# Quantised attention: two layers in one pipeline of 64 items, with byte levels and byte keys

## The diff under test

Both layers become one pipeline of 64 items: one block, the same semaphores counted on, and the weights, scales and column numbers chosen by layer (`layer_of`). Two hardware loops of 24 steps cover steps 6 to 29 and 38 to 61. The levels of the probabilities are bytes in fp16 words whose high byte is zero, so the products with the zero level go, and the factor 2^-24 goes into the scales. Values are kept once, and one product per head remains. Keys are written by ScalarE as bytes (with 128 added) in fp16 words with a zero high byte, and are no longer converted. The bias is split once into three bf16 parts, and TensorE adds them with a product of a matrix of ones and these rows. The scaling of the reciprocal denominators moves from GpSimd to VectorE, and the probabilities are made one step later, out of four buffers in place of two. The order of the work within a step changes on all engines.

```diff
-LEVEL0 = 1024.0
+LEVEL = 2.0 ** -24
...
+def pipelines(eng, step, first, last, loops):
+    t = first
+    for loop_from, unroll, rounds in loops:
+        for u in range(t, loop_from):
+            step(u, u)
+        with eng.Fori(0, rounds) as j:
+            for u in range(unroll):
+                step(j * unroll + (loop_from + u), loop_from + u)
+        t = loop_from + unroll * rounds
+    for u in range(t, last):
+        step(u, u)
...
-        QKV = dict(q=slice(0, D), k=slice(D, 3 * D), v=slice(3 * D, 5 * D))
-        whole = [sb(f"whole{i}", [P, 5 * D], I8) for i in range(2)]
-        ints = [sb(f"ints{i}", [P, 5 * D], F16) for i in range(4)]
-        e = [sb(f"e{i}", [P, H, P]) for i in range(2)]
+        cT = [sb(f"cT{i}", [P, KD, P]) for i in range(2)]
+        NV = 1
+        QV = dict(q=slice(0, D), v=slice(D, D + NV * D))
+        whole = [sb(f"whole{i}", [P, (1 + NV) * D], I8) for i in range(2)]
+        ints = [sb(f"ints{i}", [P, (1 + NV) * D], F16) for i in range(4)]
+        kw = [sb(f"kw{i}", [P, KD, 2, P], F16) for i in range(2)]
+        kbyte = [x[:, :, :, :].rearrange("c m n t -> c (m n t)").bitcast(U8)
+                 .rearrange("c (m n t byte) -> c m n t byte", m=KD, n=2, byte=2) for x in kw]
+        e = [sb(f"e{i}", [P, H, P]) for i in range(4)]
-        zero_level = sb("zero_level", [P, P], F16)
...
+        ones = sb("ones", [P, P], BF16)
+        bias_rows = [sb(f"bias_rows{i}", [P, D], BF16) for i in range(len(layers))]
+        bias_part = [sb(f"bias_part{i}", [P, D], BF16) for i in range(3)]
+        bias_left = [sb(f"bias_left{i}", [P, D]) for i in range(2)]
...
+        FIRST, LAST = -2, N + 5
+        LOOPS = [(6 + layer * B, 4, 6) for layer in range(len(layers))]
...
+                    if n == 1:
                         dve.wait_ge(row_ready, 3 * b + 1)
                         dve.reciprocal(rows[p][:, 1, :], rows[p][:, 0, :]).then_inc(row_ready, 1)
+                    if n == 2:
+                        dve.wait_ge(row_ready, 3 * b + 2)
+                        dve.tensor_scalar(rows[p][:, 2, :], rows[p][:, 1, :], sc[:, 5:6], None,
+                                          ALU.mult).then_inc(row_ready, 1)
...
-                            wait_from(dve, y_ready, 2 * (b - 1))
-                        dve.tensor_tensor(e[p][:, 4 * g:4 * g + 4, :],
+                            wait_from(dve, y_ready, 2 * (b - 3))
+                        dve.tensor_tensor(e[(r - 1) % 4][:, 4 * g:4 * g + 4, :],
...
-                        dve.wait_ge(biased, b + 1)
...
-                normalised()
                 statistics()
                 row_max(0)
+                normalised()
                 row_max(1)
                 subtract(0)
+                subtract(1)
                 denominators(0)
+                row_max(2)
                 denominators(1)
-                subtract(1)
-                row_max(2)
+                denominators(2)
+                subtract(2)
                 row_max(3)
-                subtract(2)
                 subtract(3)
...
-                def probabilities():
-                    b = t - 2
-                    if live(b):
-                        p = r % 2
-                        pool.wait_ge(row_ready, 3 * b + 2)
-                        pool.tensor_tensor(rows[p][:, 2, :], rows[p][:, 1, :], sc[:, 5:6].to_broadcast([P, H]),
-                                           ALU.mult).then_inc(row_ready, 1)
+                def probabilities(n):
+                    b = t - 3
+                    if live(b, N):
+                        p = (r - 3) % 2
                         pool.wait_ge(row_ready, 3 * b + 3)
                         wait_from(pool, yT_done, 4 * (b - 1))
-                        for n in range(2):
-                            hs = slice(8 * n, 8 * n + 8)
-                            pool.tensor_tensor(y[p][:, hs, :], e[p][:, hs, :],
-                                               rows[p][:, 2, hs, None].to_broadcast([P, 8, P]),
-                                               ALU.mult).then_inc(y_ready, 1)
+                        hs = slice(8 * n, 8 * n + 8)
+                        pool.tensor_tensor(y[p][:, hs, :], e[(r - 3) % 4][:, hs, :],
+                                           rows[p][:, 2, hs, None].to_broadcast([P, 8, P]),
+                                           ALU.mult).then_inc(y_ready, 1)
...
-                def add_bias():
-                    b = t + 1
-                    if live(b):
-                        pool.wait_ge(xn_ready, b + 1)
-                        if isinstance(b, int) and b == 0:
-                            pool.wait_ge(sh.rows_in, 32)
-                        pool.tensor_tensor(x_of(b), x_of(b), row[:, bias, :], ALU.add).then_inc(biased, 1)
+                def bias_parts():
+                    if not isinstance(t, int) or t not in range(len(layers)):
+                        return
...
+                    pool.wait_ge(bias_ready, done + 9)
+                    pool.tensor_tensor(bias_rows[t][:, :], bias_rows[t][:, :], bias_part[2][:, :],
+                                       ALU.add).then_inc(bias_ready, 1)
+                probabilities(0)
+                bias_parts()
                 halves(0)
                 halves(1)
+                probabilities(1)
                 deviation()
-                add_bias()
-                probabilities()
...
-                        k = whole[p][:, QKV["k"]].rearrange("c (m n t) -> c m n t", m=KD, n=2)
+                        act.activation(whole[p][:, QV["q"]], bank_qk[:, 0:D], ACT.Copy,
+                                       scale=scs[layer_of(r, 0)][:, 0:1]).then_inc(q_whole, 1)
+                def key_bytes():
+                    b, p = t, r % 2
+                    if live(b, N):
+                        act.wait_ge(qk_done, b + 1)
+                        wait_from(act, scores_done, 4 * (b - 1))
                         for n in range(2):
-                            act.activation(k[:, :, n, :], bank_qk[:, D:2 * D].rearrange("c (m t) -> c m t", m=KD),
-                                           ACT.Copy, scale=sc[:, 6 + n:7 + n]).then_inc(qk_whole, 1)
+                            act.activation(kbyte[p][:, :, n, :, 0], bank_qk[:, D:2 * D].rearrange("c (m t) -> c m t", m=KD),
+                                           ACT.Copy, bias=128.0, scale=scs[layer_of(r, 0)][:, 6 + n:7 + n]).then_inc(k_bytes, 1)
-                        v = whole[p][:, QKV["v"]]
-                        for n in range(2):
+                        v = whole[p][:, QV["v"]]
+                        for n in range(NV):
                             act.activation(v[:, n * D:(n + 1) * D], bank_v[:, 0:D], ACT.Copy,
-                                           scale=sc[:, 8 + n:9 + n]).then_inc(v_whole, 1)
+                                           scale=scs[layer_of(r, 0)][:, 2:3]).then_inc(v_whole, 1)
...
                 levels(0)
-                whole_qk()
+                whole_q()
+                scaled_output()
+                turned_norm()
                 levels(1)
-                turned_norm()
-                scaled_output()
+                turned_output()
                 whole_v()
-                turned_output()
+                key_bytes()
+                floated_ints()
                 exponentials(0)
-                floated_ints()
                 levels(2)
                 levels(3)
                 exponentials(1)
...
+                    if isinstance(b, int) and b % B == 0 and b > 0:
+                        pe.wait_ge(*layer.weights_in)
...
-                    v = ints[r % 4][:, QKV["v"]]
-                    for n in range(2):
-                        pe.matmul(bank_o[:, 0:D], zero_level[:, :], v[:, n * D:(n + 1) * D], start=(n == 0), stop=False)
-                        for s in range(H):
-                            h = s % 4 // 2 * 8 + s // 4 * 2 + s % 2
-                            mm = pe.matmul(bank_o[:, h * DH:(h + 1) * DH], pT[p][:, s, :],
-                                           v[:, n * D + h * DH:n * D + (h + 1) * DH], start=False,
-                                           stop=(n == 1 and s == H - 1))
+                    v = ints[r % 4][:, QV["v"]]
+                    for s in range(H):
+                        h = s % 4 // 2 * 8 + s // 4 * 2 + s % 2
+                        mm = pe.matmul(bank_o[:, h * DH:(h + 1) * DH], pT[p][:, s, :], v[:, h * DH:(h + 1) * DH],
+                                       start=True, stop=True)
                     mm.then_inc(av_done, 1)
...
+                            pe.wait_ge(k_bytes, 2 * b + 2)
...
-                        qT, kT = ints[(r - 1) % 4][:, QKV["q"]], ints[(r - 1) % 4][:, QKV["k"]]
+                        qT, kT = ints[(r - 1) % 4][:, QV["q"]], kw[p][:, :, :, :].rearrange("c m n t -> c (m n t)")
...
+                        if isinstance(b, int) and b == 0:
+                            pe.wait_ge(bias_ready, 10 * len(layers))
```

(144 more changed lines are left out.)

115 lines of the change are left out of this document (56 added, 59 removed).

## The computation

```python
def _fq(x, delta, zp, n_bits):
    xi = _round_ste(x / delta) + zp
    xq = jnp.clip(xi, 0.0, 2.0 ** n_bits - 1.0)
    return (xq - zp) * delta

def _attn(x, ctx, wq, wk, wv, wo, bo, dq, dk, dv, dw):
    q, k, v = x @ wq, ctx @ wk, ctx @ wv     # then split into heads
    sim = einsum('bhid,bhjd->bhij', _fq(q, dq, 128.0, 8), _fq(k, dk, 128.0, 8)) * SCALE
    attn = softmax(sim, axis=-1)
    out = einsum('bhij,bhjd->bhid', _fq(attn, dw, 0.0, 8), _fq(v, dv, 128.0, 8))
    return out @ wo + bo                     # heads joined before wo

h1 = _ln(x, ln1_g, ln1_b)
x = _attn(h1, h1, ...) + x
h2 = _ln(x, ln2_g, ln2_b)
x = _attn(h2, context, ...) + x
```

## The kernel as it stood

| | before |
|---|---|
| time, median of 3 runs | 1603.04 us (1600.7 to 1603.56) |
| profiled execution, its own time | 1596.0 us |
| its span in the trace | 1594.2 us |
| PE busy | 1506.7 us (95%) |
| PEld busy | 1289.5 us (81%) |
| DVE busy | 1210.9 us (76%) |
| ACT busy | 982.6 us (62%) |
| POOL busy | 1019.4 us (64%) |
| mean granted TensorE clock | 0.972 |

### One profiled run, no edit

The page is one execution under the profiler, slowest core; times in us unless marked ns, Lnnn a source line. Parts: engine busy times, 40 slices in busy tenths (PEclk is TensorE's granted clock), DMA queues, the critical chain, the costliest instruction groups (busy, mean ns, idle before and its releaser), DMA issues. The chain is left out here.

```text
span 1594.2 us, 38327 instructions
## 1 busy us (share of the span) xinstructions
PE 1506.7 (95%) x13056; PEld 1289.5 (81%) x13056; DVE 1210.9 (76%) x2130; ACT 982.6 (62%) x1865; POOL 1019.4 (64%) x1108
## 2 busy tenths in 40 slices
PE   5999999879999997999999969999999999999996
PEld 4777777657777775999999958888888888888885
DVE  6999999579999995544444357788888888888884
ACT  4999999669999996444344324444444444444452
POOL 4988898559988884544444425566666666666664
PEclk9999999889999997999999979999999999999998
DMA  9000000000000000000000000000000000000000
GB/s 342 24 1 0 0 0 0 7 15 18 14 16 15 15 10 1 1 1 0 0 0 1 1 16 12 9 16 15 15 14 14 14 14 14 14 14 15 15 8 17
DMA packets 28877, 28.65 MB, mean 18 GB/s; under 512 B 6912, under 2 KB 27520, under 8 KB 28544
## 3 DMA queue, kind: packets, MB, share of 16 engines
q1 hardware_dynamic: 28800, 27.63, 5.5%
HBM read 23.42 MB, written 4.19 MB: 17 GB/s over the span
## 5 line engine op out<-in xcount | busy, mean ns | idle before, releaser
L1156 POOL TENSOR_TENSOR rot_roped<-rot_r 128x512 f32<-128x512 f32 x128 | 167.6, 1309 | 211.5 <-DVE rot_r L1066 211.4
L304 POOL TENSOR_TENSOR a_y<-a_e,a_rows 128x1024 f32<-128x1024 f32 x128 | 240.2, 1898 | 9.1 <-PE bank L514 4.6
L289 POOL TENSOR_TENSOR a_half<-a_e 128x512 f32<-128x512 f32 x128 | 163.3, 1293 | 19.7 <-ACT a_e L396 19.7
L226 DVE TENSOR_REDUCE a_mx<-bank 128x4 f32<-128x512 f32 x256 | 163.2, 676 | 16.3 <-PE bank L503 15.8
L514 PE MATMUL bank<-cst,a_y 128*128 128x128 f32 x1024 | 169.0, 290 | 0.5 <-POOL a_y L304 0.5
L236 DVE TENSOR_TENSOR a_e<-bank,a_mx 128x512 f32<-128x512 f32 x256 | 165.6, 668 | 0.0
L388 ACT ACTIVATE a_pT<-bank 128x512 uint8<-128x512 f32 x256 | 147.0, 605 | 16.1 <-PE bank L514 13.4
L514 PEld LDWEIGHTS bank<-cst,a_y 128*128 128x128 f32 x1024 | 116.3, 144 | 48.0 <-issue 40.8
L1173 POOL TENSOR_TENSOR rot_e<-rot_e,rot_rows 128x512 f32<-128x512 f32 x128 | 130.5, 1042 | 35.7 <-DVE rot_rows L1039 35.7
L74 PE MATMUL bank<-ff_h_high,ff_w_high 128*128 128x256 f32 x512 | 146.6, 286 | 6.4 <-DVE ff_h_low L670 6.4
L755 ACT ACTIVATE ff_gl<-bank,col 128x256 f32<-128x256 f32 x128 | 60.6, 474 | 144.9 <-PE bank L74 144.9
(11 more groups left out here) (149 smaller groups left out, 4634.8 us busy)
## 6 DMA issues: line engine op xcount, KB each, us to landing
a_cT<-in_ctxT SPq DMA_DIRECT2D x32, 128.0 KB, 2.0
rot_cT<-in_ctxT SPq DMA_DIRECT2D x32, 128.0 KB, 2.1
out<-rot_fin SPq DMA_DIRECT2D x32, 128.0 KB, 1.7
xs<-in_x SPq DMA_DIRECT2D x1, 3200.0 KB, 17.2
ff_w<-in_ff_w SPq DMA_DIRECT2D x1, 2048.0 KB, 11.7
ff_w<-in_ff_w SPq DMA_DIRECT2D x1, 1024.0 KB, 14.1
Wq<-in_Wq SPq DMA_DIRECT2D x1, 1024.0 KB, 15.4
Wk<-in_Wk SPq DMA_DIRECT2D x1, 1024.0 KB, 11.6
```

The costliest lines, as they stand in the source:

```text
L226: dve.tensor_reduce(mx[p][:, 4 * g:4 * g + 4], bank_s[g % 2][:, :].rearrange("q (h k) -> q h k", h=4), AX.X, ALU.max).then_inc(max_ready, 1)
L289: pool.tensor_tensor(half[:, hs, :], e[p][:, hs, 0:P // 2], e[p][:, hs, P // 2:P], ALU.add).then_inc(half_ready, 1)
L304: pool.tensor_tensor(y[p][:, hs, :], e[p][:, hs, :], rows[p][:, 2, hs, None].to_broadcast([P, 8, P]), ALU.mult).then_inc(y_ready, 1)
L1156: pool.tensor_tensor(roped[p][:, n % 2, half * BANK:(half + 1) * BANK], r1[n % 2][:, :], r2[n % 2][:, :], ALU.add).then_inc(rope_ready, 1)
```

## On the chip

Change in run time: -4.1%.

| | before | after |
|---|---|---|
| time, median | 1602.69 us (4 runs) | 1535.86 us (1534.15 to 1537.47, 4 runs) |
| ratio, 95% interval | 1 | 0.9585 (0.9568 to 0.9601) |
| span of the profiled execution | 1594.2 us | 1535.7 us |
| PE / DVE / ACT / POOL busy | 1506.7 / 1210.9 / 982.6 / 1019.4 us | 1468.2 / 1189.8 / 918.4 / 971.8 us |
| mean step of an item in steady state | 8.79 us | 8.19 us |

The steady step is read from the starts of the output projections: 52.99 to 290.34 us over 27 items before (8.79), 54.37 to 529.13 us over 58 items after (8.19). The last line of the table says where the attention layers end, and it tells their gain, 65.8 us, without the stages behind them. Those stages, whose code did not change, took 964.5 us in the profiled execution of before and 971.8 us in that after, so the spans differ by 58.5 us only.

A forecast was written before the change was run, and what follows sets the result against it. The prediction took TensorE, in order and fullest, to set the attention step, with ScalarE just behind. 1603 - 32 (step) - 26 (seam) + 3 (set-up) = 1548 us, range 1515 to 1582.

The forecast's parts named there:

- The sum, 1548 us: Whole kernel: 1603 us less 32 for the step and 26 for the seam, plus 3 for set-up.
- TensorE sets the step: Attention layers: TensorE, in order and fullest (198.2 of 200 us busy), sets the step; it loses about 0.4 us an item.
- 0.5 us an item: Attention step: from about 8.7 to 8.2 us an item, 32 us over 64 items.
- Later probabilities take waits from GpSimd: Attention step: making the probabilities later takes away waits for the denominators; no separate size given.
- The seam, 26 us: Between the two attention layers: draining and refilling cost 30 us, of which one pipeline should return about 26.
- The set-up, 3 us: Setting up bytes and bias parts costs some 3 us.
- The way to end slower: VectorE: new 16-column multiplication held 1.2 us, giving 9.5 us an item, about 1628 us; held unlikely, slower overall 0.06.
- milder loss: Attention step: a new circle from the turned output over keys and integers back to the scores, near 8.4 us.

## Review

### Why the time was right and the reason for the step was not

**The outcome and its cause.** The kernel went from 1602.69 to 1535.86 us. Two causes share the gain about equally. The first is the seam between the layers: with the two layers as separate pipelines again, the attention stage ended 29.6 us later and the kernel took 1558.74 us. The second is the step of an item, 8.79 us before and 8.19 after, over some 60 steps. The step fell because the new order opened the circle that had set it (a circle is a chain of work on several engines from one step back to the same place in the next), and because less work lies on TensorE and in the circle of TensorE and ScalarE that bound it now. Neither alone does it: all savings in the old order left the step at 9.03 us (1591.34 us in all), and the new order with the old loads of TensorE and ScalarE, and the new bias product on top, had 9.74 us (1628.16 us), slower than the kernel before although the seam was gone.

**The sum, 1548 us: 12 us above the measured time.** Its terms missed in the same direction: 32 us for the step against 36, 26 for the seam against 29, 3 lost to the set-up against 1.4. That the step came out is in part luck: it was worked out from the removed work alone, and the removed work alone left it at 9.03 us.

**TensorE sets the step: wrong for the kernel before.** The prediction read 198.2 busy of 200 us as the bound, with ScalarE just behind and holding TensorE up. But with 18 of 34 value products and 1.1 us of ScalarE's work per item taken away, and the order kept, the step did not fall: it was 9.03 us. What set it was a circle of TensorE and VectorE: scores of the last quarter of the heads, queries and keys, scores of the first quarter, output projection (4.60 us), then residual, maxima, denominators and the subtraction that frees the score bank for the next last quarter (4.30 us). The trace of before held it: TensorE waited for VectorE's subtraction, and VectorE for the output projection, once in every step. The waits were short (0.3 and 0.4 us), and were passed over beside busy shares of 95 to 99%. ScalarE held TensorE up by at most some 0.1 us in one step of four, by the conversion that the first quarter's scores need. In the kernel after TensorE is busy 200.00 of 200 us with no wait for the conversion listed, so there the claim is nearly true; a circle over ScalarE lies within about 0.1 us of it. The Trainium skill says, in "Perfetto Trace Analysis", "Identifying the Most-Contended Engine", that the matmul busy share is a poor measure of how near TensorE is to its roofline (the best that it could do), since matmuls are pipelined; this trace agrees (busy 198.2 of 200 us, its weight loads 158.6, and no gain from fewer products in that order). The same section would optimise the fullest engine first, and TensorE's headroom it would judge by its weight loads or its share of peak work; by the weight loads this makes ScalarE (195.2 of 200 us) the fullest; relieving it and TensorE gave nothing by itself, and the measurement decides.

**0.5 us an item: near in size, for an incomplete reason.** It was measured at 0.6. In the new order the removed work does count: with TensorE's products put back the step was 8.81 us, with ScalarE's load 9.11, and with both 9.74, the sum of the two. They add because both lie in one circle, from the turned output over values, keys and conversion on ScalarE to the scores, and over the projections and value products on TensorE to the next turned output. So TensorE's savings are worth 36 us there, ScalarE's 55 and both 92, and the order alone, without them, costs more than it gives. The forecast step of 8.2 us was met; the old step was under-read, 8.7 for 8.79, from a count of maxima. ScalarE's saving, put at 1.1 us, comes to 1.2 by the rows it was taken from and to 1.09 by the rows of after (one copy of 0.47 us, and 1265 less 646 ns).

**Later probabilities take waits from GpSimd: true, and worth nothing by itself.** Of 100 us GpSimd waited 7.4 for the denominators before; after, no such wait is listed. With later probabilities in the old order the time was 1589.67 us against 1591.34. They are needed for something else. When VectorE does its second subtraction ahead of the denominators, the denominators and their two small operations (1.21, 0.25 and 0.23 us, 1.7 in all) leave the first circle, but the subtraction's 0.7 us go into a second one: GpSimd's probabilities, the normalisation held until they end, and the way to the next denominators. With that line moved, and the rest of the order as before, the time was 1542.83 us with later probabilities and 1580.34 without. That is the part of the reordering that counts most; what the rest of the new order adds, from 8.51 to 8.19 us, was not split further.

**The seam, 26 us: right**, a little short of the 29.6 us measured. **The set-up, 3 us:** 1.4 us by the start of the first output projection.

**The way to end slower: it did not happen.** The feared 1.2 us hold of the new 16-column multiplication was not there (234 ns), though not because GpSimd waited for its result, as the prediction had it: in 58 of 64 items GpSimd was at a 128x1 operation of its own meanwhile. The normalisation became shorter, 413 ns for 1514. The Trainium skill, "SBUF — State Buffer", "SBUF: two separate sides", says that VectorE in some modes and GpSimd lock one shared pair of ports for a whole instruction. The traces agree: the normalisation took 1.76 us where it began under GpSimd's products (all savings in the old order, the subtraction moved), and 0.41 where the change put it. The "milder loss", a circle from the turned output back to the scores, was named at 8.4 us, as a loss; it bounds the step now, together with TensorE's own work, at 8.19.

**Open.** That the first circle set the step in the kernel before is read from its trace; the runs that opened it were made on the changed kernel with the old order, not on the kernel before itself. Which of the two bounds of the changed kernel comes last is open too.

### What to carry to other kernels

When several engines are all over 90% busy, look for the circle: two engines that each wait for the other once per step, however shortly. Sum the work once around it, and ask of each saving whether it lies on that path; savings off it were worth nothing here until the order opened it, and then the savings on the next circle added up across engines. A pipeline's drain and refill could be read well beforehand, from the work done in that stretch against a steady one (here 26 us were forecast and 29 measured).

### What was not expected of the hardware

A VectorE instruction of unchanged code, a 128x128 multiplication in the rotary stage, took 283 ns (median) in the profiled execution of before and 1379 ns in that after; why is not shown. The stages behind the attention took between 962.3 and 971.8 us over the profiled kernels with the same code there. So times of these kernels can differ by several us through a stage that nothing touched, and the end of the attention stage is the better measure for it.

Products of fp16 words with a zero high byte kept their speed: the 16-column value products took 170 ns after and 169 before, the scores 273 and 273.
